# Key stores on a second queue, products of ones up front, and a later value split

### What is the reference?

```python
B, S, D, KV, HEADS, HD = 4, 256, 256, 8, 32, 64
c = relu((S * x + x.sum(1)) * relu(cond @ W3 + b3) @ W2 + b2)     # conditioned input
h = rms(c) * ln_w
q, k = rope(h @ wq, h @ wk); v = h @ wv                          # 8 key heads, 4 query heads for each
attn = softmax(causal(q @ k.T / 8)); x1 = c + (attn @ v) @ wo
h2 = rms(x1) * ff_ln_w                                           # top 4 of 16 experts, gated
out = x + x1 + sum_e gate_e * (silu(h2 @ w1_e) * (h2 @ w3_e)) @ w2_e
```

### Which lines change?

Twelve of the sixteen stores of key blocks (batches 0 to 2) are issued by ScalarE, between its copies of values, and those of batch 3 stay on SyncE. 18 float32 products of a 128x128 tile of ones by itself stand on TensorE behind the first product of the kernel and ahead of `cond_product`; nothing reads their output. GpSimd waits for the second norm (`hn_set` of 2, not 1) before it splits the value weights. On SyncE the load of keys and values of a step stands ahead of the store of its queries in the loop, and the transfers ahead of the loop are put in another order.

```diff
--- before.py
+++ after.py
@@ -61,6 +61,7 @@
 ORDER = [(g, b) for g in range(KV - TURNED) for b in range(B)] \
     + [(g, b) for g in range(KV - TURNED, KV) for b in range(B - 1)] + [(g, B - 1) for g in range(KV - TURNED, KV)]
 LAST = [ORDER.index((KV - 1, b)) for b in range(B)]
+WARM = 18
 STEPS = len(ORDER)
 
 
@@ -464,12 +465,12 @@
             sp.wait_ge(ff_in, 16)
             sp.dma_start(ffrow[:, :], ff_line.to_broadcast([P, D])).then_inc(ff_in, 16)
 
-            def keys_out(b):
-
-                for j in (2 * b, 2 * b + 1):
+            def last_keys_out():
+
+                for j in (2 * B - 2, 2 * B - 1):
                     sp.wait_ge(key_add, j + 1)
                     for a in range(2):
-                        sp.dma_start(k_all[b, GH * (j % 2):GH * (j % 2) + GH, a, :, :], k_out[j % 4][:, a, :])\
+                        sp.dma_start(k_all[B - 1, GH * (j % 2):GH * (j % 2) + GH, a, :, :], k_out[j % 4][:, a, :])\
                           .then_inc(key_out[j], 16)
 
             def values_out(b):
@@ -506,20 +507,17 @@
                 sp.wait_ge(attwo_split, g)
                 sp.dma_start(att_raw[:, :], attw[g]).then_inc(attw_in, 16)
 
-            keys_out(0)
+            values_out(0)
             put_queries(*at(0))
-            values_out(0)
-            keys_out(1)
             load_keys(*at(0))
             get_queries(*at(0))
             values_out(1)
             put_queries(*at(1))
-            load_raw(1)
-            keys_out(2)
             load_keys(*at(1))
             get_queries(*at(1))
+            load_raw(1)
             values_out(2)
-            keys_out(3)
+            last_keys_out()
             values_out(3)
 
             def batch(a, b):
@@ -557,8 +555,8 @@
                 if n in RAW_STEPS:
                     load_raw(RAW_STEPS[n])
                 if n + 2 < STEPS:
+                    load_keys(*at(n + 2))
                     put_queries(*at(n + 2))
-                    load_keys(*at(n + 2))
                     get_queries(*at(n + 2))
                 if n in SLOT_STEPS:
                     load_slot(RAW_SLOT + 1 + SLOT_STEPS.index(n))
@@ -609,6 +607,11 @@
                 mm = pe.matmul(psum[:, 4, k * B:(k + 1) * B], w3_sb[:, k * P:(k + 1) * P],
                                sm[:, 0:B], start=True, stop=True)
             mm.then_inc(qemb_ps, 1)
+
+
+            pe.wait_ge(ones_set, 1)
+            for _ in range(WARM):
+                pe.matmul(psum[:, 5, 0:P], ones[:, :], ones[:, :], start=True, stop=True)
 
             def cond_product(b):
 
@@ -1106,11 +1109,22 @@
                 c = one_hot[:, n % (NT - 2), 1, :, :]
                 act.activation(c, c, ACT.Copy, scale=token_one[:, n:n + 1]).then_inc(hot_set, 1)
 
+            def keys_out(b):
+
+                for j in (2 * b, 2 * b + 1):
+                    act.wait_ge(key_add, j + 1)
+                    for a in range(2):
+                        act.dma_start(k_all[b, GH * (j % 2):GH * (j % 2) + GH, a, :, :], k_out[j % 4][:, a, :])\
+                           .then_inc(key_out[j], 16)
+
             values_copy(0)
             norm_hi(2)
+            keys_out(0)
             values_copy(1)
             norm_hi(3)
+            keys_out(1)
             values_copy(2)
+            keys_out(2)
             values_copy(3)
 
             def step(*now):
@@ -1714,7 +1728,7 @@
                 hi, lo = (w[:, :, a, :].rearrange("p k (g e) -> p k g e", g=KV) for w in (k_hi, k_lo))
                 ins = pool.tensor_tensor(lo, kv_raw[:, :, :, a * HALF:(a + 1) * HALF], hi.bitcast(F32), ALU.subtract)
             ins.then_inc(kv_split, 1)
-            pool.wait_ge(hn_set, 1)
+            pool.wait_ge(hn_set, 2)
             raw = kv_raw[:, :, :, HD:2 * HD]
             hi, lo = (w[:, :, :].rearrange("p k (g e) -> p k g e", g=KV) for w in (v_hi, v_lo))
             times_one(hi, raw, [P, KD, KV, HD]).then_inc(kvh_set, 1)
```

### What does the profiler show before the change?

The page is one execution under the profiler, slowest core; times in us unless marked ns, Lnnn a source line. Parts: engine busy times, 40 slices in busy tenths (PEclk is TensorE's granted clock), DMA queues, the critical chain, the costliest instruction groups (busy, mean ns, idle before and its releaser), DMA issues.

```text
span 559.7 us, 10533 instructions
## 1 busy us (share of the span) xinstructions
PE 493.2 (88%) x3236; PEld 350.1 (63%) x3237; DVE 286.8 (51%) x773; ACT 273.1 (49%) x888; POOL 338.6 (60%) x377
## 2 busy tenths in 40 slices
PE   2998569999999999999999978958979999999960
PEld 2797346677777777777777766735546656565540
DVE  6675236555655555565555855763634334333331
ACT  6631444766667666666756654543523333333210
POOL 4656435676676766767746334235378888888860
PEclk9999688999999999999999988976989999999995
DMA  8925432444453544445432455313055555555458
GB/s 241 214 72 175 148 122 71 128 133 131 134 190 97 184 133 135 133 139 182 156 123 84 153 147 157 95 60 100 11 88 88 88 79 85 87 83 88 82 59 241
DMA packets 58097, 68.79 MB, mean 123 GB/s; under 512 B 13906, under 2 KB 52436, under 8 KB 58036
## 3 DMA queue, kind: packets, MB, share of 16 engines
q1 hardware_dynamic: 47940, 54.45, 31.5%
q0 software_dynamic: 9024, 12.71, 14.2%
q10 hardware_dynamic: 1088, 1.05, 0.6%
HBM read 45.01 MB, written 24.24 MB: 124 GB/s over the span
## 4 chain that ended last, share of the span: by engine, by line
PE 58%; DMA 14%; DVE 10%; SPq 5%; ACT 5%; issue 4%; POOL 4%; POOLq 0%; ACTq 0%; DVEq 0%
PE psum L926 14%; DMA q_part<-rot 7%; PE psum L948 6%; PE psum L708 6%; PE psum L601 6%; PE psum L735 5%; PE psum L720 5%; PE psum L603 4%; PE psum L602 4%; DMA qT<-q_part 4%; ACT prob L1066 2%; PE psum L701 2%; DVE nmax L1305 2%; PE psum L911 2%; PE psum L939 2%
## 5 line engine op out<-in xcount | busy, mean ns | idle before, releaser
L1747 POOL TENSOR_TENSOR prob<-prob,rinv 128x256 f32<-128x256 f32 (+1 forms) x128 | 103.1, 826 | 124.1 <-DVE rinv L1312 124.1
L1066 ACT ACTIVATE prob<-psum,nmax 128x128 f32<-128x128 f32 (+1 forms) x256 | 104.0, 422 | 70.9 <-DVE nmax L1305 70.9
L926 PE MATMUL psum<-exp_w,xtT 128*128 x188 | 93.6, 621 | 1.5 <-ACT xtT L1163 1.5
L1305 DVE TENSOR_REDUCE nmax<-psum 128x2 f32<-128x256 f32 (+1 forms) x128 | 65.3, 552 | 56.1 <-PE psum L708 56.0
L1815 POOL DMA_INDIRECT acc<-o_sb,token x47 | 73.9, 1572 | 18.0 <-DVE o_sb L1604 8.4
L1074 ACT ACTIVATE pT<-psum 128x768 f32<-128x768 f32 x64 | 52.0, 812 | 32.1 <-PE psum L720 32.1
L708 PE MATMUL psum<-kT,qT 64*128 64x128 f32 (+1 forms) x512 | 63.5, 369 | 0.0
L735 PE MATMUL psum<-pT,v_sb 128*64 128x256 f32 (+1 forms) x512 | 57.8, 348 | 3.7 <-DVE oT_lo L1316 3.7
L1596 DVE TENSOR_TENSOR act_sb<-psum,sil 128x256 f32<-128x256 f32 x47 | 20.0, 425 | 77.0 <-ACT sil L1176 77.0
L720 PE MATMUL psum<-sm,prob 128*128 128x128 f32 x384 | 55.6, 281 | 0.6 <-POOL prob L1747 0.6
L1066 ACT ACTIVATION_READ_ACCUMULATOR prob<-psum,nmax 128x1 f32 x256 | 53.2, 208 | 0.0
(11 more groups left out here) (209 smaller groups left out, 1013.6 us busy)
## 6 DMA issues: line engine op xcount, KB each, us to landing
exp_w<-in_expw SPq DMA_DIRECT2D x16, 768.0 KB, 5.7
q_part<-rot SPq DMA_DIRECT2D x64, 128.0 KB
qT<-q_part SPq DMA_DIRECT2D x32, 256.0 KB, 3.8
att_raw<-in_attw SPq DMA_DIRECT2D x8, 640.0 KB, 5.2
kT<-k_all SPq DMA_DIRECT2D x32, 128.0 KB
k_all<-xTs SPq DMA_DIRECT2D x16, 128.0 KB
v_all<-kv_raw SPq DMA_DIRECT2D x4, 512.0 KB, 6.8
v_sb<-v_all SPq DMA_DIRECT2D x32, 64.0 KB, 7.7
```

Of the source, the lines that this page charges most:

```text
L926: mm = pe.matmul(psum[:, UP_BANK + par, :], xtT[:, par, k, :], exp_w[:, bass.ds(e, 1), 0:2, k, :], start=k == 0, stop=k == KD - 1)
L1066: ins = act.activation(prob[:, p, h, keys], psum[:, score_bank(i, p, h), keys], ACT.Exp, bias=nmax[:, p, t, h:h + 1], accum_out=rsum[:, p, ...
L1305: ins = dve.tensor_reduce(nmax[:, p, t, :], psum[:, score_banks(i, p), t * P:t * P + (t + 1) * P], X, ALU.max, negate=True)
L1747: ins = pool.tensor_tensor(pr, pr, rinv[:, p, t, :, None].to_broadcast([P, 2, w]), ALU.mult)
```

### How fast was the old version?

| | value |
|---|---|
| median of 3 runs | 563.25 us |
| profiled execution | 561.75 us |
| its span | 559.7 us |
| TensorE matmul busy | 493.2 us (88%) |
| VectorE / ScalarE / GpSimd busy | 286.8 / 273.1 / 338.6 us |
| mean granted TensorE clock | 0.947 |

### What was expected?

Bound up to about 84 us by the norm chain, then SyncE's queue; behind that TensorE, about 8.8 us per attention step. 563.25 - 14 (front end) with nothing for the loop = about 549.5 us, range 543 to 558.

### What happened to the run time?

Slower: a run takes 7.2% more time than it did.

The changed kernel takes 601.82 us (median of 4 runs, 600.31 to 606.01) against 563.12 us before; the ratio is 1.0724, 95% interval 1.0689 to 1.0759. It is 7% slower where 549.5 us was forecast.

What follows compares the result with a forecast made beforehand.

Steps and rivals of the forecast that it cites:

- the new order: Attention loop, keys ahead of the queries' store: most key loads fit in SyncE's idle 2 us; nothing counted, with some risk.
- this side: Strongest opposite case: store of queries slips 2 us every step, 22 us lost against 14 gained, 571 us; slower had chance 0.06.
- a path of two steps: Attention loop: queries take 17.3 us for two steps through exponentials, rotation, store and fetch, against TensorE's 17.7 us.
- the gain ahead of the loop: Before the attention loop: 14 us in all, from an earlier step 2, including 4 us reaching the key products.
- The front end: Norm chain, then SyncE's queue, up to about 84 us: step 2 at about 70 us, gaining 14 us in all.
- The products of ones: Front end, TensorE: faster product spacing 5 to 7 us earlier, saving about 3 us less about 1 us of overrun.
- The later value split: Front end: split behind the second norm no longer runs beside VectorE's 2.08 us tiny step; chain loses some 3 us.
- The second queue: Twelve of sixteen key stores on ScalarE's idle queue: without their waits and issues on SyncE, step 2 at about 70 us.
- SyncE's lumps: Front end: SyncE's queue issues the key blocks in lumps of 4.84 and 4.10 us, with step 2 beginning at 84 us.

### Why was the prediction wrong?

"The trip" is here the time from the first issue of a query store to the fetch that waits for it, and "a step" the time from fetch to fetch, both as means over 18 to 23 steps of an execution.

**The main cause.** The kernel became 7% slower because in the attention loop the load of keys now stands ahead of the store of queries, and both run on few DMA engines, by all signs partly the same ones. The swap alone, made in the kernel before, took 605.65 us; with only the swap undone the changed kernel took 560.77 us. With the load of keys alone put back behind the store it took 558.61 us, and with the load of values alone put back 597.29 us, so it is the keys. The load of keys names its 64 rows twice through a leading dimension of 2, and the trace has 2 of 16 engines busy for it (DMA share 0.13, 47 GB/s, 23.5 GB/s an engine; read in the kernel before from 144.5 to 145 us, when the store had landed). At that rate its 128 rows of 1 KB take 131 KB / 47 GB/s = 2.8 us, an estimate. The store has a slowest dimension of 4 (query heads) and shows a share of 0.26 to 0.28. The trace then shows four engines busy and after them two alone until the fetch goes out: this fits a store whose rows on two of its four engines begin only behind the keys' rows. Stores that left 0.6 to 0.8 us behind the keys took 9.0 to 9.7 us, in the kernel with only the keys ahead, and two that left more than those 2.8 us behind them (3.2 and 4.4 us) took 5.3 and 5.0 us. When the same 128 rows of keys were loaded as two transfers of 64 rows each, ahead of the store as in the change, the kernel took 550.66 us and the trip 4.9 us; so the order costs time only where the load that comes first runs on so few engines; the rows and bytes ahead were the same.

The Trainium skill, in DMA: Bandwidth & Descriptors, section Rules for kernel authors, says that an outermost dimension of size c < 16, with a leading zero-stride broadcast as its example, confines the whole transfer to at most c engines. By that rule the keys run on at most 2 engines and the query store on at most 4; the trace agrees with 0.13 and 0.27 of 16. The Trainium skill, on the same page, section Why a DMA increments its semaphore by 16 and not by 1, adds that a transfer issued as these are uses the lowest-numbered engines. No view here shows the number of an engine, so that keys and store share two is inferred, from the tail on two engines and from the run with the keys split.

**Why a longer trip became time.** SyncE waits for the store before it issues the fetch and all that follows. So store, fetch, loads of the next step and next store are a circle: 8.4 us of trip, 0.4 us for the fetch, 1.1 us for keys and values, and 0.5 us in the steps that load weights make 9.9 to 10.4 us, against a measured step of 10.5 us. The rotated queries have one buffer, so GpSimd too waits for the landing (44.2 us in all, 3.6 us before), and its rotation of 1.4 us ends about as late as SyncE's issues in the steps without a load of weights. Before it was 6.3 us of trip and some 2 us in which SyncE waited for the rotation, within TensorE's 8.8 us. The trip grew by 2.1 us, and the 29 steps behind the fetch of step 2 took 308.5 us and not 265.2 us.

**The step of the prediction that failed.** The prediction counted nothing for the new order, since most of the key and value issues fit in the 2 us in which SyncE idles ahead of a store. (The idle time that it read, 153.07 to 155.46 us, also holds two issues; 1.5 us were left.) The issues did fit: the store left 2.05 us behind the fetch, against 2.57 us before. But the forecast reasoned with issue time only and kept the trip of the store fixed, and it was the trip that grew, from 6.3 to 8.4 us. The prediction did name this side: the store slips by 2 us in each step, and the kernel ends at 571 us. That the size came out at 2.1 us is partly luck, for what came late was the landing and not the issue. And it was put into a path of two steps, (17.3 + 2 - 17.7) / 2 = 0.8 us a step. The delay acts once in every step, since the single buffer and SyncE's wait allow the queries of one step in flight; the measured price was 1.5 to 1.7 us a step.

Of the 52 us between forecast and measurement some 41 us are the loop order (601.82 against 560.77 us) and some 11 us the gain ahead of the loop that did not come (560.77 against 549.5 us).

**The front end, forecast at 14 us.** With the old loop order and all other parts of the change the kernel took 560.77 us, ratio 0.9977 (0.9947 to 1.0007): nothing measurable of the 14 us. Step 2 was to begin at 70 us and not at 84 us; with the change its queries were fetched at 80.74 us. That is the second step that failed. The account of it, point by point, is read from traces, and no run isolates a part:

- The products of ones did more than was said. The real products start every 0.12 us from 12 us on, 11 us earlier where 5 to 7 us were expected, and the products of ones ended at 10.3 us, 1.6 us ahead of the first real one. The first key product moved from 27.4 to 22.2 us.
- The later value split did not take its collision away but moved it: VectorE's tiny step of 2.08 us in the second norm became one of 2.42 us in the third, while GpSimd's split ran from 23.16 to 25.60 us. The first query store went out at 36.3 us against 38.1 us, so 1.7 us of the 5.2 us were left.
- The second queue gave little. ScalarE issued the key blocks of batch 1 by 42.1 us, but SyncE's load of those keys waited 7.0 us for them, until 53.9 us. From 50 to 54 us the DMA share is 0.27 with 95 to 98 GB/s: key stores have a slowest dimension of 4 too, and whichever engine issues them they fill four DMA engines. The forecast took SyncE's lumps of 4 to 5 us for issue cost of that queue; ScalarE took 5.33 us for the four issues of batch 2, and SyncE 5.90 us for those of batch 3.

The Trainium skill, in DMA: Bandwidth & Descriptors, section Rules for kernel authors, says that spreading transfers over issuing engines does not help bandwidth and only saves sequencer time; the 7.0 us wait and the fetch for step 2, at 80.74 us against 80.24 us before, agree.

The kernel with the keys split took 550.66 us, close to the 549.5 us of the forecast, but that is no proof of its sum: it needed an edit that the change does not have.

### What carries over to other kernels?

Look at the DMA share behind each small transfer that something waits for: here a flat 0.13 or 0.27 at some 23 GB/s an engine meant a transfer on 2 or 4 engines, and one such transfer held up the other while most of the 16 engines were idle. Before a transfer is put ahead of another, ask which engines both run on and for how long, not only what the issue costs; splitting a broadcast load so that each part has 64 rows outermost cost 0.6 us of issue and was worth 8% here. A wait of the issuing engine for its own store, with one buffer behind it, makes a circle; once it is longer than the work of the busiest engine, whatever lengthens it is paid in full in every step.

### What had not been expected of the hardware

- The load of keys seems to delay the store's completion from behind it too. With the keys behind it the trip was 6.2 to 6.4 us, and with keys ahead on many engines and nothing behind it 4.9 us. The load of values does not: with it right behind the store at 103.01 us, and the keys long out, the trip was 4.95 us. In the kernel before, the stretch from 143 to 145 us shows two engines busy (0.13), and the fetch goes out at 144.21 us. No run has the split keys behind the store, so the cause is open.
- 256 rows of 256 bytes ahead of the store cost it nothing visible (trip 6.2 us), while 128 rows of 1 KB on two engines cost 2 us, and the same 128 rows as two loads of 64 cost nothing: how many engines carry the rows mattered more than their number.
- In the kernel before, the granted clock reads 1.00 from 10 to 20 us although products of 256 columns start every 0.21 us there and every 0.12 us later. That column alone does not tell at which of the two levels (1.2 and 2.4 GHz) TensorE runs in the first microseconds; the spacing of equal products does.
